# Experts' tiles laid from the end of their rows, padding rows in front of each region, and the spreading stage's first group and tail reordered

## The edit

The regions' starts move by 128 rows, the 128 rows in front of each are filled with padding rows once, in the first feed-forward stage, and the table lays each expert's tiles so that the last tile ends with the expert's last row. The stores at computed addresses go. The first group's slots are placed one tick earlier, the second group's rows are made before the loop, and ScalarE runs a Silu before its first copy. All 16 weight splits now lie between the ticks; of experts 0 to 3 the first half of the low part is made after the loop, for experts 0 and 1 from a second fetch. `count_tick` is not called by anything; TensorE's loop goes by `place_tick`.

```diff
--- before.py
+++ after.py
@@ -190,8 +190,9 @@
                 @block.sync
                 def _(sp):
                     spare_filled = sem(name + "_spare_filled")
-                    sp.dma_start(spare[0], spare[1]).then_inc(spare_filled, 16)
-                    sp.wait_ge(spare_filled, 16)
+                    for to, of in spare:
+                        sp.dma_start(to, of).then_inc(spare_filled, 16)
+                    sp.wait_ge(spare_filled, 16 * len(spare))
 
             @block.vector
             def _(dve):
@@ -997,13 +998,13 @@
 
 
 def spread(nc, sem, name, X, norm, ident, router_tables, later_raw, slot_no, ebase, ws, last_rows, raw_of, again_of, w13, w2,
-           tile_table, pad_rows, shares, xg):
+           tile_table, shares, xg):
 
 
 
 
     ws13, ws2, xT_hi, xT_lo, first, hid, hT_hi, hT_lo, raw13 = ws
-    tile_row, tile_expert, pad_start = tile_table
+    tile_row, tile_expert = tile_table
     with ExitStack() as mem:
         def sb(n, shape, dt=F32):
             return mem.enter_context(nc.sbuf_tensor(n, shape, dt))
@@ -1018,7 +1019,7 @@
         raw2 = [sb(f"{name}_raw{p}", [HK, 2, DIM]) for p in range(2)]
         raw = [raw13[p] + [raw2[p][:, j, :] for j in range(2)] for p in range(2)]
         again = [raw2[p][:, :, :] for p in range(2)] + [router.rows[0][0:HK, 2 * p:2 * p + 2, 0:DIM] for p in range(2)]
-        wide = [sb(f"{name}_{n}", [P, EXPERTS]) for n in ("count", "number", "incl", "delta", "unit")]
+        wide = [sb(f"{name}_{n}", [P, EXPERTS]) for n in ("count", "number", "incl", "delta", "unit", "start")]
         whole = sb(name + "_whole", [P, EXPERTS], I32)
         reached, tile4, tile_sum = sb(name + "_reached", [P, 2, EXPERTS]), sb(name + "_tile4", [P, 2, 2]), sb(name + "_tile_sum", [P, 2])
         names = ("x_turned", "xT_hi_ready", "xT_lo_ready", "h_made", "first_ready", "prod_ready",
@@ -1029,16 +1030,21 @@
         raw_loaded = [sem(f"{name}_raw_loaded{p}") for p in range(2)]
         again_loaded, again_used = [sem(f"{name}_again_loaded{p}") for p in range(4)], sem(name + "_again_used")
         table_links, tile_ready, table_turned = (sem(f"{name}_{n}") for n in ("table_links", "tile_ready", "table_turned"))
-        starts_ready, padded = (sem(f"{name}_{n}") for n in ("starts_ready", "padded"))
+        rest_loaded = [sem(f"{name}_rest_loaded{p}") for p in range(2)]
         pairs = TILES // 2
 
-        split_order = list(range(4, EXPERTS)) + list(range(4))
-        in_ticks = EXPERTS - 4
+        LATE = 4
+        split_order = list(range(LATE, EXPERTS)) + list(range(LATE))
+        split_ticks = [4 + 27 * i // EXPERTS for i in range(EXPERTS)]
+        lows = [2 * i + 2 for i in range(EXPERTS - LATE)] + [2 * (EXPERTS - LATE) + i + 1 for i in range(LATE)]
 
         def choose_tick(g):
             return GT * g + (GT if g else GT - 1)
 
         def place_tick(g):
+            return GT * g + (GT + 1 if g else GT - 1)
+
+        def count_tick(g):
             return GT * g + (GT + 1 if g else GT)
 
         def of(tick, n):
@@ -1062,6 +1068,7 @@
                         to = (w13, w2)[j // 2][0][0:(P, HK)[j // 2], j % 2, e, :]
                         nc.scalar.copy(to, raw[i % 2][j]).then_inc(high_ready, 1)
 
+                nc.scalar.activation(first[:, 0:EXPERTS], router.iota, ACT.Silu)
                 high(0)
                 for n in range(TILES + 1):
                     if n % 2 == 0 and n // 2 + 1 < pairs:
@@ -1081,10 +1088,9 @@
                                        ).then_inc(hT_hi_ready, 1)
                     if n % GT == GT - 1:
                         router.squash(act, n // GT)
-                    if n % 2 and n // 2 < in_ticks:
-                        split(n // 2)
-                for i in range(in_ticks, EXPERTS):
-                    split(i)
+                    for i in range(EXPERTS):
+                        if split_ticks[i] == n:
+                            split(i)
 
             @block.vector
             def _(dve):
@@ -1099,12 +1105,13 @@
 
                 def split(i):
                     e = split_order[i]
-                    for j in range(2):
+                    for j in range(1 if e < LATE else 0, 2):
                         dve.wait_ge(high_ready, 4 * i + j + 1)
                         vec.tensor_tensor(w13[1][:, j, e, :], raw[i % 2][j], w13[0][:, j, e, :].bitcast(F32),
                                           ALU.subtract).then_inc(low_ready, 1)
 
                 router.apply(dve, 0)
+                router.apply(dve, 1)
                 vec.tensor_copy(router.later, later_raw[:, 0, :])
                 vec.tensor_copy(router.ones, later_raw[:, 1, :]).then_inc(narrowed, 1)
                 low(0)
@@ -1130,34 +1137,42 @@
                         router.choose(dve, g)
                     for g in of(place_tick, n):
                         router.place(dve, g)
-                    if n % GT == 1 and n // GT + 1 < GROUPS:
+                    if n % GT == 1 and 2 <= n // GT + 1 < GROUPS:
                         router.apply(dve, n // GT + 1)
-                    if n >= 2 and n % 2 == 0 and n // 2 - 1 < in_ticks:
-                        split(n // 2 - 1)
-
-                count, number, incl, delta, unit = (t[:, :] for t in wide)
-                c = Chain(dve, table_links, 16)
+                    for i in range(EXPERTS):
+                        if split_ticks[i] == n - 1:
+                            split(i)
+
+                count, number, incl, delta, unit, start = (t[:, :] for t in wide)
+                c = Chain(dve, table_links, 20)
                 c.item(0)
                 c.link(vec.memset(unit, 1.0), wait=False)
                 dve.wait_ge(router.slots_ready, GROUPS)
-                vec.tensor_copy(pad_start, base).then_inc(starts_ready, 1)
                 c.link(vec.tensor_tensor(count, base, ebase, ALU.subtract))
                 c.link(vec.tensor_scalar(whole[:, :], count, float(P - 1), None, ALU.add))
                 c.link(vec.tensor_scalar(whole[:, :], whole[:, :], 7, None, ALU.arith_shift_right))
                 c.link(vec.tensor_copy(number, whole[:, :]))
                 c.link(vec.tensor_tensor_scan(incl, unit, number, 0.0, ALU.mult, ALU.add))
                 c.link(vec.tensor_scalar(delta, number, -float(P), float(CAP), ALU.mult, ALU.add))
+                c.link(vec.scalar_tensor_tensor(out=start, in0=delta, scalar=float(P - CAP), in1=count, op0=ALU.add, op1=ALU.add))
+                c.link(vec.tensor_tensor(delta, delta, start, ALU.subtract), wait=False)
                 c.link(vec.tensor_tensor(reached[:, :, :], slot_no.unsqueeze(2).to_broadcast([P, 2, EXPERTS]),
                                          incl.unsqueeze(1).to_broadcast([P, 2, EXPERTS]), ALU.is_ge))
+                c.link(vec.tensor_tensor(delta[:, 0:EXPERTS - 1], delta[:, 0:EXPERTS - 1], start[:, 1:EXPERTS], ALU.add))
                 c.link(vec.tensor_reduce(tile4[:, 1, :], reached[:, :, 0:EXPERTS - 1], AX.X, ALU.add))
                 c.link(vec.tensor_tensor(reached[:, :, :], reached[:, :, :], delta.unsqueeze(1).to_broadcast([P, 2, EXPERTS]),
                                          ALU.mult))
                 c.link(vec.tensor_reduce(tile_sum[:, :], reached[:, :, :], AX.X, ALU.add))
+
+                c.link(vec.tensor_scalar(tile_sum[:, :], tile_sum[:, :], start[:, 0:1], None, ALU.add))
                 vec.scalar_tensor_tensor(out=tile4[:, 0, :], in0=slot_no, scalar=float(P), in1=tile_sum[:, :],
                                          op0=ALU.mult, op1=ALU.add).then_inc(tile_ready, 1)
                 router.wait_spread(dve, ROW_BUFS - 1)
-                for i in range(in_ticks, EXPERTS):
-                    split(i)
+                for e in (LATE - 2, LATE - 1, 0, 1):
+                    p = e % 2
+                    if e < 2:
+                        dve.wait_ge(rest_loaded[p], 16)
+                    vec.tensor_tensor(w13[1][:, 0, e, :], raw[p][0 if e >= 2 else 1], w13[0][:, 0, e, :].bitcast(F32), ALU.subtract)
                 dve.wait_ge(table_turned, 1)
                 vec.tensor_copy(tile_row, router.ps_r[0:1, 0:SLOT_TILES])
                 vec.tensor_copy(tile_expert, router.ps_r[0:1, 2 * P:2 * P + SLOT_TILES])
@@ -1237,15 +1252,12 @@
                 for i in range(EXPERTS):
                     if i >= 2:
                         sp.wait_ge(high_ready, 4 * (i - 1))
-                        sp.wait_ge(low_ready, 2 * (i - 1))
+                        sp.wait_ge(low_ready, lows[i - 2])
                     for j in range(4):
                         sp.dma_start(raw[i % 2][j], raw_of(j, split_order[i])).then_inc(raw_loaded[i % 2], 16)
-                sp.wait_ge(starts_ready, 1)
-                _, values = nc.values_load_multi_w_load_instructions(
-                    pad_start[0:1, :], engines=[mybir.EngineType.SP], min_val=0, max_val=REGION - P,
-                    skip_runtime_bounds_check_because="a sum of a region's start and a count of at most TOKENS")
```

(16 more changed lines are left out.)

## The program it belongs to

```python
def _L1_ffn_ref(x, gate_w, gate_b, w1_shared, w2_shared, w3_shared, w1_routed, w2_routed, w3_routed):
    logits = jnp.einsum('ed,btd->bte', gate_w, x)
    scores = jax.nn.sigmoid(logits) + gate_b
    weights, indices = jax.lax.top_k(scores, 4)              # 4 of 16 experts
    weights = weights / weights.sum(-1, keepdims=True)
    shared_out = jax.nn.silu(x @ w1_shared) * (x @ w3_shared) @ w2_shared
    one_hot = jax.nn.one_hot(indices, n_experts, dtype=x.dtype)
    router_probs = (weights[..., None] * one_hot).sum(-2)
    h1 = jnp.einsum('btd,edc->btec', x, w1_routed)           # c = 176
    h2 = jnp.einsum('btd,edc->btec', x, w3_routed)
    h3 = jax.nn.silu(h1 * h2)
    experts_out = jnp.einsum('btec,ecd->bted', h3, w2_routed)
    return shared_out + jnp.einsum('bted,bte->btd', experts_out, router_probs)

x = x + 0.5 * _L0_ffn_ref(_layernorm(x), ...)
x = x + _L0_attn_ref(_layernorm(x), ...)
x = x + 0.5 * _L0_ffn_ref(_layernorm(x), ...)
x = x + 0.5 * _L1_ffn_ref(_layernorm(x), ...)     # moe1
x = x + _L1_attn_ref(_layernorm(x), ...)
x = x + 0.5 * _L1_ffn_ref(_layernorm(x), ...)     # moe2
```

## The kernel as it stood

| | us |
|---|---|
| median of three executions | 1982.47 (1981.55 to 1983.8) |
| the profiled execution's own time | 1987.16 |
| its span | 1985.4 |
| first and last GpSimd scatter's start in the first layer's spreading stage | 664.61, 836.12 |
| first row load of the first layer's routed stage, issued | 850.38 |
| first row load of the second layer's routed stage, issued | 1588.61 |

### One profiled run, no edit

The page is one execution under the profiler, slowest core; times in us unless marked ns, Lnnn a source line. Parts: engine busy times, 40 slices in busy tenths (PEclk is TensorE's granted clock), DMA queues, the critical chain, the costliest instruction groups (busy, mean ns, idle before and its releaser), DMA issues. The chain is left out here.

```text
span 1985.4 us, 40246 instructions
## 1 busy us (share of the span) xinstructions
PE 1520.5 (77%) x10176; PEld 1218.8 (61%) x10177; DVE 1298.4 (65%) x3562; ACT 791.5 (40%) x1947; POOL 669.8 (34%) x762
## 2 busy tenths in 40 slices
PE   3969999999787665189999956786656099999940
PEld 3958333333676555179999953444655099999940
DVE  5854577777666656456666659885665456666658
ACT  2124456555112443145555531112543155555520
POOL 0000344433200477624444430000577534444420
PEclk9989799999888777589999987887767599999975
DMA  5027323331001344644444445201343644444457
GB/s 163 1 87 262 116 79 86 94 95 32 0 1 37 106 154 139 207 111 120 120 121 119 119 149 193 85 0 37 131 146 135 206 114 118 123 120 122 120 191 279
DMA packets 178659, 230.28 MB, mean 116 GB/s; under 512 B 67560, under 2 KB 136008, under 8 KB 177992
## 3 DMA queue, kind: packets, MB, share of 16 engines
q1 hardware_dynamic: 146884, 150.68, 26.2%
q0 software_dynamic: 26112, 73.44, 10.1%
q10 hardware_dynamic: 5584, 5.25, 0.8%
HBM read 134.87 MB, written 101.06 MB: 119 GB/s over the span
## 5 line engine op out<-in xcount | busy, mean ns | idle before, releaser
L1448 POOL DMA_INDIRECT y_rows<-moe_routed_y,moe_routed_dest x288 | 276.1, 959 | 396.9 <-DVE moe_routed_y L1389 387.2
L990 POOL DMA_INDIRECT expert_rows<-moe_spread_router_rows,moe_spread_router_slot_i x192 | 192.5, 1003 | 431.0 <-DVE moe_spread_router_slot_i L982 374.9
L1424 PE MATMUL moe_routed_ps_h<-moe_w_hi,moe_routed_xT_hi 128*128 x576 | 212.2, 368 | 1.0 <-DVE moe_routed_xT_lo L1368 1.0
L611 ACT ACTIVATE at_w<-at_s 128x1024 f32<-128x1024 f32 x192 | 155.6, 811 | 127.5 <-PE at_s L671 124.0
L1368 DVE TENSOR_TENSOR moe_routed_xT_lo<-moe_routed_ps_x,moe_routed_xT_hi 128x256 fp32r<-128x256 f32 x288 | 122.2, 424 | 100.9 <-ACT moe_routed_xT_hi L1339 100.6
L1424 PE MATMUL moe_routed_ps_h<-moe_w_lo,moe_routed_xT_hi 128*128 x576 | 187.6, 326 | 0.0
L1424 PE MATMUL moe_routed_ps_h<-moe_w_hi,moe_routed_xT_lo 128*128 x576 | 187.5, 325 | 0.0
L1408 PE MATMUL moe_routed_ps_x<-ident,moe_routed_rows 128*128 128x128 f32 x576 | 113.7, 279 | 90.0 <-DMA moe_routed_rows<-expert_rows 82.6
L1380 DVE TENSOR_TENSOR moe_routed_hid_in<-moe_routed_first,moe_routed_ps_h 128x176 f32<-128x176 f32 x288 | 97.1, 337 | 108.0 <-ACT moe_routed_first L1353 106.8
L690 PE MATMUL at_o<-at_w,at_v 128*32 128x512 f32 (+3 forms) x1536 | 167.0, 508 | 0.0
L1435 PE MATMUL moe_routed_ps_y<-moe_w_hi,moe_routed_hT_hi 88*128 x576 | 162.6, 282 | 0.3
(11 more groups left out here) (250 smaller groups left out, 3758.8 us busy)
## 6 DMA issues: line engine op xcount, KB each, us to landing
moe_routed_rows<-expert_rows SPq DMA_DIRECT2D x288, 128.0 KB, 2.1
parts<-pr_parts SPq DMA_DIRECT2D x16, 1024.0 KB, 5.9
sm_sm_combine_rows<-y_rows SPq DMA_DIRECT2D x32, 512.0 KB, 4.5
combine_rows<-y_rows SPq DMA_DIRECT2D x32, 512.0 KB, 6.0
Q_staged<-parts SPq DMA_DIRECT2D x192, 64.0 KB
K_staged<-parts SPq DMA_DIRECT2D x192, 64.0 KB
moe_raw<-in_w SPq DMA_DIRECT2D x64, 176.0 KB
moe_spread_raw<-in_w SPq DMA_DIRECT2D x64, 88.0 KB
```

Of the source, the lines that this page charges most:

```text
L611: nc.scalar.activation(w[n % W_BUFS][:, :, c:], ps_s[n % S_SLOTS][:, :, c:], ACT.Relu).then_inc(w_ready[0], 1)
L990: self.nc.gpsimd.indirect_dma_start(out=self.xg[:, :], out_offset=bass.IndirectOffsetOnAxis(ap=self.slot_i[p][:, k, j:j + 1], axis=0), in_ ...
L1424: last = nc.tensor.matmul(ps_h[q][:, 0:2 * HID], xT[a][q][:, k, :], w13[b][:, k, bass.ds(expert, 1), :].rearrange("p a n -> p (a n)"), sta ...
L1448: nc.gpsimd.indirect_dma_start(out=out[:, :], out_offset=bass.IndirectOffsetOnAxis(ap=dest[:, p:p + 1].bitcast(I32), axis=0), in_=y[p % RI ...
```

## A guess before measuring

The prediction took the late weights to end each spreading stage, behind GpSimd. About 10 and 11 us from the tail plus 2 to 3 per layer from GpSimd's earlier start made 13 per layer, 26 in all: 1956 us, range 1949 to 1965.

## Measured

New time over old: 0.993, so faster.

The median is 1968.28 us (1966.28 to 1970.24) against 1982.01 for the kernel before in all its executions; the ratio is 0.993, with a 95% interval of 0.9915 to 0.9944. That is faster by about 14 us, where 26 were forecast, and above the range's upper end of 1965. The profiled execution took 1970.24 us, 17 less than the one of before.

The account below looks back on a forecast made before the run.

Parts of the forecast that it names:

- The direction and its cause: Spreading stages' end: faster, chance 0.94, because SyncE's 16 padding stores, 11.4 us of issuing before w2's fetch, go.
- the forecast had 21: Spreading stages' end: weights finishing almost with GpSimd gives about 10 us in the first layer and 11 in the second.
- The weights would end together with GpSimd: Spreading stage's end: without the stores the weights, 11.8 and 12.7 us behind GpSimd before, end almost together with it.
- 2 to 3 us a layer kept of the first group's earlier start: Spreading stage's start: of nearly 5 us from GpSimd's earlier start, 2 to 3 us per layer remain.
- the forecast's nearly 5 us: Stage's start: Silu table load 1.28 us, TensorE's wait 2.2 us, first slots ahead of next tile's work some 1.4 us.
- the ring of three row buffers: Scatters' row buffers: named with the added splits as giving back some of the earlier start's nearly 5 us.
- these splits: Four more weight splits in the ticks: give back some of the nearly 5 us; VectorE and ScalarE have room.
- 1.5 us for landing and 1.5 for the change of stage: Stage's end: GpSimd's end needs some 1.5 us for landing; routed tiles begin about 1.5 us after the stage ends.
- The other side: Ticks: added splits and TensorE's first-mask wait cost over 15 us per layer, GpSimd starves, about 1988 us; slower 0.03.

## Review

### Why the forecast had the right side and twice the gain

**The direction and its cause were right.** The main cause of the 14 us is that the 16 padding stores are gone from the end of each spreading stage: SyncE issued them for 11.4 us before it fetched w2 again, and so the weights ended the stage. Now GpSimd's last scatter ends it, and the next stage's first load follows 5.9 and 5.8 us behind that scatter in place of 13.3 and 14.2. That is 15.9 us less in the two layers, where the forecast had 21. The last scatter itself ends 0.3 and 0.5 us later after the stage's start than before (199.0 against 198.7, 199.4 against 198.9), so the stages give 15.1 of the 16.9 us by which the profiled span is shorter; the other 1.7 lie ahead of the first expert layer, where executions of the other kernels with the same padding fill differ by up to 2.5 us, so they aren't put down to the change. With the layout alone changed (no padding stores; first group and weight splits as before), the trace has the same 5.9 and 5.8 us, and the kernel took 1972.0 us against 1983.7.

**The weights would end together with GpSimd: right.** VectorE's last subtraction for the weights ends at 834.6 us, GpSimd's last scatter at 835.7.

**First step that failed: 2 to 3 us a layer kept of the first group's earlier start; none was kept.** The first scatter comes even sooner than the forecast's nearly 5 us: it begins 19.7 us after the stage's start instead of 26.2. But only the slots of the first group (four tiles of 128 tokens, 16 scatters) were placed earlier; those of the others are still chosen one tick and placed two ticks (a tick is the pass for one tile) behind the group's last tile. Group 1 therefore begins only 2.5 us sooner, with GpSimd idle for 4.3 us ahead of it. With choosing and placing moved to the fourth tick for every group, GpSimd no longer waited for slots at all behind the first group, its last scatter ended at 191 us instead of 199 after the stage's start, and the kernel took 1956.3 us (ratio 0.9873 with 0.9853 to 0.9893): a gain that GpSimd's waits for later slots had kept back. That this is the 1956 us of the forecast is chance: it is the time of another kernel. So neither the ring of three row buffers nor the tiles' pace bounded the string of scatters in the kernel after; the forecast had named the ring as one of two reasons to keep only a part. The place of the slots in the ticks held it, together with slower scatters.

The 6.5 us of the first layer are used up by both: behind the first scatter GpSimd's waits for slots are 10.3 us instead of 7.0, and the 128 scatters were busy 131.5 us instead of 128.3. The four weight splits that were moved into the ticks are part of the second: with only 12 in the ticks the scatters of the two layers were busy 129.1 and 128.4 us in place of 131.5 and 132.3, the string from first to last scatter was 175.7 and 176.9 us in place of 179.3 and 179.4, and the kernel took 1966.5 us. The forecast had named these splits as something that gives a part back, but as work for VectorE and ScalarE, which have room; what they cost is GpSimd's time. The timeline of the kernel after shows one such meeting (GpSimd first, VectorE below):

```profile
687.13 2.02 POOL L991 DMA_INDIRECT expert_rows<-moe_spread_router_rows,moe_spread_router_slot_i  x1 [0.30 <-issue]
689.46 1.64 POOL L991 DMA_INDIRECT expert_rows<-moe_spread_router_rows,moe_spread_router_slot_i  x1 [0.30 <-issue]
```

```profile
687.38 0.95 DVE L1110 TENSOR_TENSOR moe_w_lo<-moe_raw,moe_w_hi 128x352 fp32r<-128x352 f32 x2
```

The scatter that meets the two subtractions takes 2.02 us, the median one 0.96. With these subtractions taken from VectorE, and their low parts written by ScalarE as zeros, the scatters were busy 123.6 us in all.

**Second step that failed: 1.5 us for landing and 1.5 for the change of stage.** From the last scatter's end to the next first load it takes 5.9 us, not 3. The step left out a drain of 2.7 us that GpSimd makes at the stage's end, once its scatters have landed; with it left out of the kernel the 5.9 us became 3.2. The two terms that the forecast had were sized rightly: 1.7 us from the last scatter's end to the start of the drain, 1.5 from its end to the first load. The forecast had taken the change of stage from a stage that VectorE ended. There the same drain cost nothing:

```profile
L1048 POOLq DRAIN  x2: 2666/2669/2672, 840.6 to 1578.9; - x2
```

In the first layer of the kernel before it was over at 843.3 us, 5.6 us ahead of VectorE's last subtraction. This is 2.8 us in each layer, 5 to 6 of the missing 12; the first group's 2 to 3 us a layer are 5 more, and the last scatter's being later is 0.8.

**The other side** (the four added splits slow the ticks by over 15 us a layer) didn't happen: the last scatter moved by half a microsecond.

### What to carry to other kernels

When a chain of one engine's issues ends a stage, an earlier start of its first item is worth only what the slots of all later items also gain: look at that engine's waits item by item, and move the producer for every item, not for the first. When the engine that ends a stage changes, size the change of stage anew from that engine's own end, drain included. And ask of work that is moved to an engine with room whom it holds up meanwhile, not only whether it fits.

### What the runs showed of the hardware

An indirect scatter of 128 rows kept GpSimd 0.96 us in the median, and with the slots at hand the next began 0.30 us later. A subtraction of a weight split on VectorE, which reads two tiles in SBUF, can lengthen it: in the first layer of the kernel after, all nine scatters over 1.25 us (up to 2.07) overlap such a subtraction, and without these subtractions on VectorE the mean of the 96 scatters that read the first two row buffers fell from 1038 to 967 ns. Not every meeting costs: of the 48 subtractions of this layer 16 overlap only scatters of at most 1.0 us, and what decides it no run shows. The subtractions of 128x352 took 0.505 to 0.530 us each, whatever they met, so it is the scatter that was held up. The Trainium skill, page "SBUF — State Buffer", section "Who interferes with whom", says that a "DVE instruction with two SBUF inputs contends with a GpSimd instruction that reads SBUF"; the trace agrees, with 0.96 us becoming 2.02 beside two subtractions of 0.95 us in all. The same section infers that such subtractions don't hold up the making of descriptors for GpSimd's DMAs; here the scatters as a whole were held up, and whether in the reading of the slots or in the making of descriptors no run shows.

GpSimd's extra drain at the end of a stage took 2.7 us, after scatters for all of which it had already waited, and it delays the next stage only where GpSimd is the last to finish: it cost 2.7 us in the kernel after and nothing in the kernel before.
